# Causal attention in steps of two units, with the normalisation on GpSimd

**Profile.** One profiled execution on the slowest core, in us unless ns is written; L12 is line 12 of the kernel. 1 busy time (PEld: TensorE's weight loads), 2 busy tenths in 40 slices (PEclk: granted clock), 3 DMA queues, 4 the chain that ended last, 5 costly groups with the idle time before them and its releaser, 6 DMA issues. The chain is left out here.

```text
span 2910.4 us, 52812 instructions
## 1 busy us (share of the span) xinstructions
PE 2818.1 (97%) x18329; PEld 2175.6 (75%) x18329; DVE 2069.3 (71%) x4604; ACT 1680.6 (58%) x3921; POOL 550.5 (19%) x456
## 2 busy tenths in 40 slices
PE   6999999979999999999999999999999999699997
PEld 5888888866666666666666666666666666499997
DVE  6555555447888888888888888888888888555542
ACT  4444444326666666666666666666666666444442
POOL 3112112201022011120220111202201112223332
PEclk9999999989999999999999999999999999899999
DMA  4222221110000000000000000000000000233331
GB/s 166 73 72 72 72 72 65 51 58 1 8 16 8 8 7 11 12 8 8 15 8 8 7 15 7 8 8 15 8 8 7 15 0 9 82 93 90 101 72 19
DMA packets 80909, 100.47 MB, mean 35 GB/s; under 512 B 14895, under 2 KB 70464, under 8 KB 80782
## 3 DMA queue, kind: packets, MB, share of 16 engines
q1 hardware_dynamic: 59502, 80.23, 8.2%
q0 software_dynamic: 21280, 18.89, 4.6%
HBM read 60.23 MB, written 39.06 MB: 34 GB/s over the span
## 5 line engine op out<-in xcount | busy, mean ns | idle before, releaser
L1077 DVE TENSOR_REDUCE a_nmax<-a_s_ps 128x2 f32<-128x1024 f32 x512 | 623.1, 1217 | 132.5 <-PE a_s_ps L984 113.1
L1183 ACT ACTIVATE a_probs<-a_s_ps,a_nmax 128x128 f32<-128x128 f32 (+3 forms) x1024 | 529.7, 525 | 108.0 <-DVE a_s_ps L1085 105.1
L984 PE MATMUL a_s_ps<-a_k_halves,a_q_halves 64*128 64x512 f32 x3072 | 495.6, 427 | 8.8 <-ACT a_probs L1183 8.7
L1100 DVE TENSOR_SCALAR a_probs<-a_probs,a_rden 128x128 f32<-128x128 f32 (+3 forms) x1024 | 421.7, 454 | 9.2
L995 PEld LDWEIGHTS a_pt_ps<-ident,a_probs 128*128 128x128 f32 x2560 | 270.7, 141 | 190.5 <-issue 189.2
L995 PE MATMUL a_pt_ps<-ident,a_probs 128*128 128x128 f32 x2560 | 392.1, 284 | 3.0 <-ACT a_pT L1193 2.9
L984 PEld LDWEIGHTS a_s_ps<-a_k_halves,a_q_halves 64*128 64x128 f32 x3072 | 250.1, 185 | 193.2 <-issue 134.8
L1269 POOL TENSOR_TENSOR a_ao<-a_ao,a_part 128x512 f32<-128x512 f32 x96 | 126.4, 1317 | 1237.3 <-ACT a_part L1169 1237.3
L1193 ACT COPY a_pT<-a_pt_ps 128x256 f32<-128x256 f32 (+3 forms) x256 | 177.5, 693 | 149.2 <-PE a_pt_ps L995 149.2
L962 PE MATMUL a_pj_ps<-a_x_hi,a_w_hi 128*128 128x512 f32 x512 | 223.7, 437 | 14.5 <-DVE a_x_lo L1059 10.1
L1193 ACT COPY pT<-a_pt_ps 128x256 f32<-128x256 f32 (+3 forms) x256 | 177.5, 693 | 80.8 <-PE a_pt_ps L995 80.8
(11 more groups left out here) (161 smaller groups left out, 6383.8 us busy)
## 6 DMA issues: line engine op xcount, KB each, us to landing
pT<-in_L_ffn_W SPq DMA_DIRECT2D x14, 1024.0 KB, 6.1
n_x<-in_L_attn_x SPq DMA_DIRECT2D x16, 512.0 KB, 6.5
n_base<-in_L_attn_x SPq DMA_DIRECT2D x16, 512.0 KB, 4.4
xnT_dram<-n_xnT SPq DMA_DIRECT2D x16, 512.0 KB, 5.6
h_dram<-n_h SPq DMA_DIRECT2D x16, 512.0 KB, 5.3
out<-n_base SPq DMA_DIRECT2D x16, 512.0 KB, 2.9
tokens<-xnT_dram SPq DMA_DIRECT2D x16, 512.0 KB, 3.3
out<-a_ao POOLq DMA_DIRECT2D x16, 512.0 KB
```

The costliest lines, as they stand in the source:

```text
L984: last = nc.tensor.matmul(s_ps[:, u % S_RING, h, :], nat["q"][rows, p % 2, qn, qb * P:(qb + 1) * P], nat["k"][rows, p % 2, kn, :], start=n ...
L1077: nc.vector.tensor_reduce(nmax[:, u % P_RING, :], s_ps[:, u % S_RING], AX_X, ALU.max, negate=True)\
L1100: last = nc.vector.tensor_scalar(pr, pr, rden[:, u % P_RING, h:h + 1], None, ALU.mult)
L1183: last = nc.scalar.activation(probs[:, u % P_RING, h, 0:n], s_ps[:, u % S_RING, h, 0:n], ACT.Exp, bias=nmax[:, u % P_RING, h:h + 1], accum ...
```

**Timings so far.**

| what | before |
|---|---|
| time, median of 3 runs (lowest to highest) | 2911.97 us (2911.13 to 2915.02) |
| profiled execution: its own time / its span | 2912.05 us / 2910.4 us |
| busy over the span: PE, DVE | 2818.1 us (97%), 2069.3 us (71%) |
| busy over the span: ACT, POOL | 1680.6 us (58%), 550.5 us (19%) |
| attention: first and last transpose of probabilities begin at | 665.5 us, 2507.3 us |
| row maxima (DVE), 512 of them, mean of one | 1217 ns |
| normalisation (DVE), 1024 of them, mean of one | 454 ns |
| mean granted TensorE clock, share of full speed | 0.99 |

**Computes.**

```python
xn = _layernorm(x)                       # x: 16 batches x 512 tokens x 256
# attention, 16 heads of 64
q, k, v = split(xn @ Wq, xn @ Wkv)
s = einsum('bhid,bhjd->bhij', q * scale, k)
gm = max(s, axis=-1)                     # over the whole row, before the causal mask
p = where(causal_mask, 0.0, exp(s - gm))
out = einsum('bhij,bhjd->bhid', p, v) / (sum(p, axis=-1) + EPS)
attn = out @ Wo + bo
# a mixture of 7 routed experts (top 2, with a capacity) and one shared expert
ffn = routed(layernorm(xn)) + (silu(h @ W1s) * (h @ W3s)) @ W2s
return x + attn + ffn
```

**Modification.** The loop goes over steps of two units instead of units, two steps a pair. TensorE does both score blocks of a step in a row; the first step of a pair then does all value products of the pair before in one block. A step's two transposed units follow, each with a piece of projection behind it. The bank of the values now also takes the q and k pieces (`qk_ps`), and the other bank the v and output pieces (`vo_ps`). The normalisation moves from VectorE to GpSimd, and the evacuation of the odd transposed units from ScalarE to VectorE. The routing entries are sent one in each step, and the signal that they are sent comes at the end of the last batch.

```diff
+        qk_ps = ps("a_qk_ps", [P, N])
+        vo_ps = ps("a_vo_ps", [P, N])
-        def piece_at(u):
-            p, qb = divmod(u, NB)
-            if qb >= 2:
-                return ("qk"[qb - 2], p + 2, 0)
-            return ("v", (p + 1) // 2, qb) if p % 2 == 1 else ("o", p // 2 - 2, qb)
+        def piece_at(n):
+            p, j = divmod(n, 4)
+            if j % 2 == 1:
+                return ("qk"[j // 2], p + 2, 0)
+            return ("v", (p + 1) // 2, j // 2) if p % 2 == 1 else ("o", p // 2 - 2, j // 2)
...
+            def query_key(b, n):
+                pe.wait_ge(qk_evac, qks(b, n))
+                pe.wait_ge(ot_evac, b * PAIRS + (n // 4 + 1))
+                project(piece_at(n), qk_ps, b + 1 + of_next(piece_at(n)))
...
+            def values(b, p):
+                pe.wait_ge(pt_evac_even, b * (UNITS // 2) + 2 * (p + 1))
+                pe.wait_ge(pt_evac_odd, b * (UNITS // 2) + 2 * (p + 1))
+                pe.wait_ge(vo_evac, vos(b, 4 * p))
+                pe.wait_ge(qk_evac, qks(b, 4 * (p + 1)))
+                pe.wait_ge(ot_evac, b * PAIRS + (p + 1))
+                for k in range(NB):
                     for h in range(2):
                         col = (p % 2) * P + h * DH
-                        last = nc.tensor.matmul(ot_ps[h * DH:(h + 1) * DH, k * P:N],
+                        last = nc.tensor.matmul(qk_ps[h * DH:(h + 1) * DH, k * P:N],
...
             def batch(b, steps):
-                for u in range(steps):
-                    p, qb = divmod(u, NB)
-                    if has_unit(b, u + S_RING):
-                        scores(b, u + S_RING)
-                    if has_unit(b, u - 1):
-                        turn(b, u - 1)
-                    if has_piece(b, u):
-                        ...
-                    if qb in (1, 2) and has_pair(b, p - 1):
-                        values(b, p - 1, (2 * qb - 2, 2 * qb - 1))
+                for s in range(steps):
+                    p, half = divmod(s, 2)
+                    if has_step(b, s + 1):
+                        for u in (2 * s + 2, 2 * s + 3):
+                            scores(b, u)
+                    if half == 0 and has_pair(b, p - 1):
+                        values(b, p - 1)
+                    if has_step(b, s):
+                        turn(b, 2 * s)
+                    if has_piece(b, 2 * s):
+                        value_out(b, 2 * s)
+                    if has_step(b, s):
+                        turn(b, 2 * s + 1)
+                    if has_piece(b, 2 * s + 1):
+                        query_key(b, 2 * s + 1)
...
 VectorE, a step
+                    if low_due and half == 0:
+                        low(piece_at(2 * s - 1), qk_ps, qks(b, 2 * s - 1))
+                    if scored:
+                        maxima(b, u)
+                        mask(b, u)
+                    if low_due and half == 1:
+                        low(piece_at(2 * s - 1), qk_ps, qks(b, 2 * s - 1))
+                    if scored:
+                        maxima(b, u + 1)
+                        mask(b, u + 1)
+                    if half == 0 and has_pair(b, p - 1):
+                        output_low(b, p - 1)
...
+                    if scored:
+                        add_eps(b, u)
+                        invert(b, u)
+                    if has_step(b, s):
+                        turned(b, 2 * s + 1)
+                    if scored:
+                        add_eps(b, u + 1)
+                        invert(b, u + 1)
...
 ScalarE, a step
+                    if has_piece(b, 2 * s - 1) and not (known(b) and b * STEPS + s == 0):
+                        high(piece_at(2 * s - 1), qk_ps, pieces(b, 2 * s - 1))
...
+                    if half == 1 and has_step(b, s):
+                        turned(b, 2 * s)
+                    if has_step(b, s + 1):
+                        exps(b, u)
+                    if half == 0 and has_pair(b, p - 1):
+                        output_high(b, p - 1)
+                    if half == 0 and has_step(b, s):
+                        turned(b, 2 * s)
+                    if has_step(b, s + 1):
+                        exps(b, u + 1)
+                    if has_piece(b, 2 * s):
+                        ...
...
 GpSimd
+            def normalise(b, u):
+                pool.wait_ge(rden_ready, b * UNITS + (u + 1))
+                pool.sem_inc(turnstile, 1)
+                for h in range(2):
+                    pr = probs[:, u % P_RING, h, 0:(u % NB + 1) * P]
+                    last = nc.gpsimd.tensor_scalar(pr, pr, rden[:, u % P_RING, h:h + 1], None, ALU.mult)
+                last.then_inc(normed, 1)
...
+                for s in range(steps):
+                    if has_step(b, s):
+                        if s == 0:
+                            copy_entries(b)
+                        elif s <= PER:
+                            enter(s - 1)
+                    if has_step(b, s + 1):
+                        normalise(b, 2 * s + 2)
+                        normalise(b, 2 * s + 3)
```

More of the change, by code:

```diff
@@ L811, in phase_attention @@
     UNITS = PAIRS * NB
+    STEPS = 2 * PAIRS
+    SLOTS = 4 * PAIRS
     INNER = HEADS * DH
@@ L924, in of_next, with counted @@
             return first_pair(piece) >= PAIRS
-        FIRST_SCORES = 3
-        AHEAD = [("q", 0, 0), ("k", 0, 0), ("v", 0, 0), ("v", 0, 1), ("q", 1, 0), ("k", 1, 0)]
-        def uses_before(b, u):
+        def counted(b, n, kinds):
             if not known(b):
[L932 to L937, removed]
@@ L939, in phase_attention @@
-        PRODUCTS = [(0, 0), (0, 1), (1, 0)]
-        def highs_before(b, u):
-            return b * (2 * PAIRS) + (4 + 2 * (u // NB) + max(u % NB - 2, 0))
+                per = SLOTS // 2 * (len(kinds) // 2)
+                inside = len([m for m in range(SLOTS) if m < n % SLOTS and piece_at(m)[0] in kinds]) + n // SLOTS * per
+                return b * per + (inside + counted(1, 0, kinds) - per)
+            before = [m for m in range(b * SLOTS + n) if has_piece(*divmod(m, SLOTS))]
+            return len([m for m in FIRST if m[0] in kinds]) + len([m for m in before if piece_at(m % SLOTS)[0] in kinds])
@@ L945, in phase_attention, with pieces, qks, vos @@
+        def pieces(b, n):
+            return counted(b, n, "qkvo")
+        def qks(b, n):
+            return counted(b, n, "qk")
+        def vos(b, n):
+            return counted(b, n, "vo")
         block = cx.enter_context(nc.Block())
@@ L961, in project @@
                     for n, (w, x, c) in enumerate(passes):
-                        last = nc.tensor.matmul(pj_ps[:], w[:, m, c, r * P:(r + 1) * P], x[:, c, :],
+                        last = nc.tensor.matmul(out[:], w[:, m, c, r * P:(r + 1) * P], x[:, c, :],
                                                 start=n == 0, stop=n == len(passes) - 1)
@@ L969, in project @@
                         for n, (w, x, c) in enumerate(passes):
-                            last = nc.tensor.matmul(pj_ps[:, j * 2 * P:(j + 1) * 2 * P], x[:, c, t * P:(t + 1) * P],
+                            last = nc.tensor.matmul(out[:, j * 2 * P:(j + 1) * 2 * P], x[:, c, t * P:(t + 1) * P],
                                                     w[:, 2, c, g * 2 * P:(g + 1) * 2 * P],
@@ L979, in scores @@
                 if qb == 0:
-                    pe.wait_ge(pj_evac, projected(b, p))
+                    pe.wait_ge(qk_evac, 2 if known(b) and b * PAIRS + p == 0 else qks(b, 4 * (p - 1)))
                 for n, (qn, kn) in enumerate(PRODUCTS):
@@ L991, in turn @@
                 pe.wait_ge(normed, b * UNITS + (u + 1))
-                pe.wait_ge(pt_evac, b * UNITS + (u + 1))
+                if u % 2 == 1:
+                    pe.wait_ge(pt_evac_even, b * (UNITS // 2) + (u + 1) // 2)
+                elif not (known(b) and b * UNITS + u == 0):
+                    pe.wait_ge(pt_evac_odd, b * (UNITS // 2) + u // 2)
                 for h in range(2):
@@ L997, in turn, with out_project @@
                 last.then_inc(pt_done, 1)
[L999 to L1005, removed]
+            def values(b, p):
[5 more added lines that the diff above has]
+                for k in range(NB):
                     for h in range(2):
                         col = (p % 2) * P + h * DH
-                        last = nc.tensor.matmul(ot_ps[h * DH:(h + 1) * DH, k * P:N],
+                        last = nc.tensor.matmul(qk_ps[h * DH:(h + 1) * DH, k * P:N],
                                                 v_sb[:, (p // 2) % 2, k, col:col + DH], pT[p % 2][:, h, k, k * P:N],
                                                 start=k == 0, stop=k == NB - 1)
[L1011 to L1016, removed]
+                last.then_inc(ot_done, 1)
+            def out_project(b, g, half):
                 pe.wait_ge(ot_evac, b * PAIRS + (2 * g + 3))
@@ L1021, in out_project @@
                     for n, (r, o, w) in enumerate(passes):
```

(120 more changed lines are left out.)

146 lines of the change are left out of this document (65 added, 81 removed).

**Outcome.** New time over old: 1.0036, so close to no change.

The changed kernel takes 2922.37 us (median of 8 runs, 2920.58 to 2929.48) against 2913.03 us of the kernel before on the same chip: ratio 1.0036, 95% interval 1.0025 to 1.0046. It is 9 us slower. The forecast was 2860 us.

What follows compares the result with a forecast made beforehand. The prediction took TensorE to bound attention; between 38 us and 83 us it took 60 us as won by its order, less 8 us for a later routed phase. It forecast 2860 us, range 2815 to 2925 us.

Steps and rivals of the forecast that it cites:

- 52 were forecast as won: Whole kernel: 60 us taken as won by TensorE's order, less 8 us for a later routed phase.
- TensorE bounds attention: Attention: TensorE busy 199.59 of 200 us, so only the order on it can bring anything.
- the edges of blocks: TensorE, each pair: two score blocks' edges and one value block's saved, 0.6 us, perhaps one or two of 0.08.
- These two terms: TensorE's score and value blocks: each block carries about 0.2 us of edge beyond its columns or matmuls.
- the edge of a value block: TensorE's values: blocks of 1.72 and 0.87 us, 384 columns at 0.64 us, so about 0.2 us isn't columns.
- The other 0.29: Last projection matmul before the values: 0.31 instead of 0.23 us; perhaps one or two such 0.08 us saved a pair.
- The step that failed: GpSimd: normalising a pair takes 6.6 us, under 14 us with entries and parts, results due only a step later.
- The rate: GpSimd's normalisation: taken at the 1.31 us of an add of 512 columns, 6.6 us for a pair's 2560 columns.
- The sends of routing entries and the adds of output parts: GpSimd: counted with the normalisation into a load that stays under 14 us a pair.
- The strongest way to a slower kernel: TensorE waits at scores or transposes, 0.4 us in each of 256 steps, giving 2962 us; slower by over 0.2%: 0.19.
- Two smaller terms: VectorE loses 1.6 us of normalising a step, gains less in copies; score-buffer work of about 5.5 us mostly fits 7.2 us.
- The 8 us taken off for a later start of the routed phase: Routed phase: may start some us later, as its queue is announced at the end; 8 us off the gain.

**Why the prediction was wrong.**

The main cause: the work that left VectorE came to stand on GpSimd, in a chain that TensorE waits for in nearly every pair of heads (104 such waits in 14 batches of 8 pairs). With GpSimd's multiplications cut to 128 columns and all else as changed, the kernel took 2828.6 us and not 2922.4. Of these 94 us, 11.5 are waits at the turn of the batch loop; the other 82 or so went with GpSimd's work, against a gain of the new order of 105 us.

The sign of the result hangs on something smaller. At the turn of the batch loop TensorE stood still for 16.7 us in the profiled execution of the changed kernel and not at all in that of the kernel before. By subtraction, an estimate, the changed kernel would take 2905 us without these waits and be 8 us faster than the kernel before. The prediction did not foresee them, and their cause stays open. But they don't explain why 9 us were lost where 52 were forecast as won: most of that is GpSimd.

Point by point.

- That TensorE bounds attention, so that only its order can bring something: right. A pair of heads took 14.46 us before and takes 13.64 us where it waits for nothing (measured with VectorE's row-sum operations moved ahead, and again with GpSimd's work cut), 0.82 us x 128 = 105 us. I had put the edges of blocks at 0.3 to 0.65 us a pair; it was more than the upper end. Of it 0.38 are the scores (four blocks of 0.89 us became two of 1.59) and 0.15 the values (2.46 us became 2.31). These two terms were nearly right; the edge of a value block came out as 0.23 us because it was worked out from durations, and the distances between starts (1.66 and 0.80 us) give the 0.15 that was won.

  The other 0.29 had been put at 0.16 at most. They are two passages from a projection into a score or value block that are gone (a projection matmul of 512 columns costs 0.31 us there and not 0.23, one of 256 columns 0.21 and not 0.12), and two blocks of transposes in each pair that now follow a projection and not a score block, 0.06 us each (four transposes take 0.35 us and not 0.41 to the next block, eight 0.79 and not 0.85).

  The Trainium skill, "TensorEngine Tiling (Array Packing)", Key Properties, says that a change of tiling mode drains TensorE. The score matmuls use half the rows and the value matmuls half the columns of the array, and the trace agrees as far as it can: fewer changes, less time. It doesn't tell the change of mode from other costs at the start of a block.

- The step that failed: "at that rate normalising a pair's 2560 columns takes 6.6 us, and with entries and parts it stays under 14 us, with its results due only a step later". It weighed GpSimd's load and not the path. The load does fit: GpSimd is busy 153 of 200 us. But the third and fourth units' normalisations come one behind the other, 5.55 us, and can't begin until the third unit's exponentials and reciprocal are done, 6.0 us after the step's scores began (1570.39 to 1576.37): 11.58 us to the transposes, where TensorE is ready after 11.28. So each usual pair loses 0.36 us (14.00 against 13.64): 0.30 of wait, and 0.06 as the eight transposes after the wait take 0.85 us and not 0.79. That it is this path was shown by moving two operations of 0.16 us on VectorE ahead of one of 0.69 us: all work was kept, GpSimd began 0.9 us earlier, and the kernel took 2875.3 us, 47 us less than the changed one.

- The rate was too low as well: the add of 1.31 us for 512 columns stood for the multiplication, which took 1.56 us; a pair is 8.7 us, not 6.6. The Trainium skill, "GPSIMD Engine Reference", Engine selection, has it that with one input GpSimd runs roughly at line rate, and with two about twice as slow as VectorE. The trace bears out the second part (adding two tiles of 128x1024 took 2.48 us on GpSimd, and subtracting two of that size 1.22 us on VectorE), but not the first as a rule: a copy of 512 columns took 604 ns, while this multiplication by a number a partition, with one tile as input, took 1560, more than the add of two such tiles (1267).

- The sends of routing entries and the adds of output parts I had counted into a sum, though they stand in GpSimd's queue ahead of a normalisation. They make the larger waits, 0.8 to 1.2 us in some steps. With the entries left out the changed kernel took 2876.6 us, 46 us less, of which 10.8 are shorter waits at the turn of the loop; without them and with VectorE's two operations moved ahead it took 2847.2 us.

- The strongest way to a slower kernel was that the coarser steps make TensorE wait 0.4 us in each of 256 steps, less the 52 us won, which gave 2962 us; slower had a chance of 0.19. The waits came in that size, though the coarse steps alone don't make them: a batch of 16 steps is 116.69 - 110.61 = 6.1 us shorter with GpSimd's work cut; 0.8 of these are at the turn of the loop, which leaves 5.3 us, 0.33 us a step, for GpSimd. All new waits together are 0.46 us a step. 2962 us was too much because the order won 105 and not 52 us. The sum: 8 pairs x 0.82 us are 6.6 us a batch won, 7.3 us of new waits of all kinds, so 0.7 us a batch lost (115.96 to 116.69).

- Two smaller terms: VectorE gave up 1.8 us of normalising a step (four multiplications of 454 ns on average) and not 1.6, and took on copies of 0.96 us. That two maxima, two masks and an exponential fit before a score buffer comes round was right: in all of attention TensorE waited for ScalarE's exponentials 1.5 us, once.

- The 8 us taken off for a later start of the routed phase weren't there: TensorE was idle 13.0 us before its first routed transposes, and 13.1 us in the kernel before. The end of attention and its tail took 6 us more (from the last low part of x to those transposes, 163.1 us against 157.1), and the start of attention 7.6 us less, so that these two all but cancel.

- Neither half of the change wins alone. With the normalisation kept on VectorE the new order took 2970.8 us, as VectorE (busy 174.5 of 200 us) gave the bank of the values free about 1 us late in each pair; with the old order and GpSimd's normalisation it took 2968.4 us, as its queue held TensorE up 1.2 and 2.0 us in each batch. Together they lose 9 us, since the order needs VectorE's time and pays for it with GpSimd's.

**What to carry to other kernels.**

When work moves to a slower engine, don't only add up that engine's time for a period: follow one item from its release to the instruction that needs it, with everything that stands before it in the engine's queue, and compare it with the time in which the consumer comes round. A step that takes two items at once makes them wait for each other on every engine that is serial: the second item's deadline is the one to look at. If such a wait is short, look first at what stands ahead of the chain's small operations: here 0.33 us of work placed 0.9 us earlier was worth 47 us.

**What the runs showed of the hardware.**

Some of VectorE's instructions got longer in the runs where GpSimd works more. The clearest is the 128x1024 subtraction of the low part of x, with two inputs in the on-chip memory outside PSUM: 1.22 us before, and 1.90 us in the old order with GpSimd's normalisation, where it ran beside an add on GpSimd (1588.12 to 1590.03 us against 1587.66 to 1588.94). In the changed kernel, where GpSimd was idle beside it, it took 1.22 us again. The Trainium skill, "GPSIMD Engine Reference", Key points, says that GpSimd shares its memory interfaces with VectorE, and that the two contend when VectorE's instruction has two inputs in that memory or is in a mode that uses two ports. The trace agrees for the two inputs. The row maxima, which read the scores' bank, stayed at 1217 ns.

The mean of the 128x2 addition on VectorE was 159 ns before, 285 ns in the changed kernel, and 165 ns with GpSimd's work cut to 128 columns; single ones took up to 0.87 us. That GpSimd is busy is not enough for it, though: with VectorE's two operations moved ahead and the entries left out it took 163 ns, while GpSimd was busy 142 of 200 us. Its cause stays open.

At the turn of the batch loop TensorE at times stood still for 2.1 to 3.1 us with nothing to wait for in the trace. The row of such waits in the changed kernel, the row of its queue of instructions, and that of the kernel before, which has no such wait:

```profile
PE a_s_ps L1009 <- issue: 16.7, 6, 3.1
```

```profile
q8 instruction: 92, 1.51, 0.2%
```

```profile
q8 instruction: 38, 0.62, 0.1%
```

Six of them go with 54 more packets of instructions, nine each. The other runs keep to it: two waits and 56 packets with GpSimd's work cut and again without the entries, seven and 101 with VectorE's two operations moved ahead, six and 92 without the entries and with those two moved ahead, five and 83 with the normalisation on VectorE, none and 38 in the old order with GpSimd's normalisation. It looks as if the loop's instructions are fetched anew at such a turn; that wasn't tested. It cost the changed kernel 17 us in the profiled execution, and may be why its runs lie further apart (2920.6 to 2929.5 us) than those of the kernel before (2911.0 to 2915.0 us).
